# Attention over 1,601 keys: the key pieces are squared by ScalarE from PSUM, the norms' fold moves one slot back, and VectorE forms the keys' low part

## The edit

ScalarE squares each key piece out of the PSUM bank right after it has copied it, so the bank and ScalarE are held until the square is written; the square waits until VectorE has summed the square two pieces before. VectorE forms `kT_lo` behind the slot's second scaling of scores. The sums of the third and fourth piece move to slots 0 and 1 of the next step; fold, mean and the turning of the norms move one slot back each (to slots 1, 1 and 3), and GpSimd's power to slot 2.

```diff
-    SUM_AT = {3: 0, 5: 1, 6: 2}
+
+    SUM_AT = {3: (2, 0), 5: (2, 1), 0: (1, 2), 1: (1, 3)}
+    FOLD_AT = 1
...
-            def squares(b, h, g):
-
-                a, z = CHUNKS[g]
-                pool.wait_ge(kT_raw_ready, at(b, h, 2, NC, g + 1))
-
-                wait_from(pool, k_summed, at(b, h, 2, NC, g - 1))
-                pool.tensor_tensor(k_sq[:, g % 2, 0:z - a], kT_raw[:, g % 2, 0:z - a], kT_raw[:, g % 2, 0:z - a],
-                                   ALU.mult).then_inc(k_squared, 1)
-
-            def split_keys(b, h, g):
-
-                a, z = CHUNKS[g]
-                pool.wait_ge(kT_hi_ready, at(b, h, 2, NC, g + 1))
-                pool.tensor_tensor(kT_lo[:, h % 2, a:z], kT_raw[:, g % 2, 0:z - a], kT_hi[:, h % 2, a:z],
-                                   ALU.subtract).then_inc(kT_lo_ready, 1)
-
...
-                    if norm and j == 1:
+                    if norm and j == FOLD_AT + 1:
                         inverse_norms(b, h)
-                    if project and j in KEY_AT:
-                        squares(b, h, KEY_AT[j])
-                        split_keys(b, h, KEY_AT[j])
...
                 act.wait_ge(kT_ready, at(b, h, 2, NC, g + 1))
 
-                wait_from(act, k_squared, at(b, h, 2, NC, g - 1))
                 wait_from(act, kT_lo_ready, at(b, h, 2, NC, g - 1))
                 act.activation(kT_raw[:, g % 2, 0:z - a], kT_ps[:, 0:z - a], ACT.Copy).then_inc(kT_raw_ready, 1)
+
+                wait_from(act, k_summed, at(b, h, 2, NC, g - 1))
+                act.activation(k_sq[:, g % 2, 0:z - a], kT_ps[:, 0:z - a], ACT.Square).then_inc(k_squared, 1)
...
+
+            def keys_lo(b, h, g):
+
+                a, z = CHUNKS[g]
+                dve.wait_ge(kT_hi_ready, at(b, h, 2, NC, g + 1))
+                dve.tensor_tensor(kT_lo[:, h % 2, a:z], kT_raw[:, g % 2, 0:z - a], kT_hi[:, h % 2, a:z],
+                                  ALU.subtract).then_inc(kT_lo_ready, 1)
...
                     if scores and j in SCORES:
                         scale_scores(b, h, *SCORES[j][0])
-                    if norm and j == 0:
-                        sum_squares(b, h, 1, NC - 1)
+                    if j in SUM_AT and SUM_AT[j][0] == 1 and norm:
+                        sum_squares(b, h, *SUM_AT[j])
                     if project and j in KEY_AT:
                         keys_hi(b, h, KEY_AT[j])
                     if project and j in VALUE_AT[h % 2]:
                         values_lo(b, h, VALUE_AT[h % 2][j])
-                    if norm and j == 2:
+                    if norm and j == FOLD_AT + 2:
                         turn_norms(b, h)
                     if scores and j in SCORES:
                         scale_scores(b, h, *SCORES[j][1])
-                    if norm and j == 0:
+                    if project and j in KEY_AT:
+                        keys_lo(b, h, KEY_AT[j])
+                    if norm and j == FOLD_AT:
                         mean_squares(b, h)
...
-                    if project and j in SUM_AT:
-                        sum_squares(b, h, 2, SUM_AT[j])
+                    if j in SUM_AT and SUM_AT[j][0] == 2 and project:
+                        sum_squares(b, h, *SUM_AT[j])
...
                 wait_from(pe, kT_raw_ready, at(b, h, 2, NC, g))
+                wait_from(pe, k_squared, at(b, h, 2, NC, g))
...
-                wait_from(pe, s_copied, at(b, h, 0, NSC, 0))
+                wait_from(pe, s_copied, at(b, h, 0, NSC, 2 * FOLD_AT))
...
-                if norm and n == 3:
+                if norm and n == 2 * FOLD_AT + 3:
                     pe.wait_ge(k_ms_ready, at(b, h, 1, Q32, Q32))
...
-                    if norm and j == 0:
+                    if norm and j == FOLD_AT:
                         fold_sums(b, h)
```

## The program it belongs to

```python
def rms_norm(x, w, eps=EPS):
    xf = x.astype(jnp.float32)
    var = jnp.mean(xf * xf, axis=-1, keepdims=True)
    return w * (xf * jax.lax.rsqrt(var + eps)).astype(x.dtype)
...
q = (hidden_states @ Wq).reshape(B, S, N_HEADS, HEAD_DIM)
k = (encoder_hidden_states @ Wk).reshape(B, S_enc, N_KV_HEADS, HEAD_DIM)
v = (encoder_hidden_states @ Wv).reshape(B, S_enc, N_KV_HEADS, HEAD_DIM)
q = rms_norm(q, q_norm_w)
k = rms_norm(k, k_norm_w)
...
scores = jnp.einsum('bqhd,bkhd->bhqk', q, k) * scale
probs = jax.nn.softmax(scores, axis=-1)
out = jnp.einsum('bhqk,bkhd->bqhd', probs, v)
```

## Baseline

| | |
|---|---|
| time, median of 3 runs | 3859.49 us (3855.47 to 3860.98) |
| the profiled execution's own time, and its span | 3848.29 us, 3846.5 us |
| granted TensorE clock, mean share of full speed | 0.944 |
| busy in the span: TensorE matmul, weight load | 3316.2 us (86%), 3143.2 us (82%) |
| VectorE, ScalarE, GpSimd | 2471.2 us (64%), 1880.4 us (49%), 1997.2 us (52%) |
| GpSimd: squares, keys' low part, norms' power | 484.6 us, 497.5 us, 310.9 us |
| ScalarE: copy of the key pieces (`kT_raw`) | 251.2 us in 512, mean 491 ns |
| VectorE: rounding of the key pieces (`kT_hi`) | 255.5 us in 512, mean 499 ns |

### Profiler output for the unedited kernel

One profiled execution on the slowest core, in us unless ns is written; L12 is line 12 of the kernel. 1 busy time (PEld: TensorE's weight loads), 2 busy tenths in 40 slices (PEclk: granted clock), 3 DMA queues, 4 the chain that ended last, 5 costly groups with the idle time before them and its releaser, 6 DMA issues. The chain is left out here.

```text
span 3846.5 us, 82732 instructions
## 1 busy us (share of the span) xinstructions
PE 3316.2 (86%) x22408; PEld 3143.2 (82%) x22408; DVE 2471.2 (64%) x6787; ACT 1880.4 (49%) x3584; POOL 1997.2 (52%) x1719
## 2 busy tenths in 40 slices
PE   7689999999999999999999999999999985875264
PEld 5489999989999999999999999999999984764254
DVE  7567777777777777777777777777777763554122
ACT  5445555555555555555555555555555552221132
POOL 1465555555555555555555555555555532264686
PEclk9899999999999999999999999999999997887687
DMA  3312222222222222222222222222222217230488
GB/s 122 133 65 71 70 71 78 71 76 80 70 70 70 73 76 71 75 70 70 70 72 77 71 70 70 70 70 70 75 76 70 70 50 172 64 68 12 109 197 198
DMA packets 299195, 315.43 MB, mean 82 GB/s; under 512 B 132976, under 2 KB 250608, under 8 KB 298736
## 3 DMA queue, kind: packets, MB, share of 16 engines
q1 hardware_dynamic: 282608, 296.64, 26.0%
q0 software_dynamic: 16384, 16.89, 2.5%
HBM read 261.43 MB, written 52.04 MB: 81 GB/s over the span
## 5 line engine op out<-in xcount | busy, mean ns | idle before, releaser
L672 POOL TENSOR_TENSOR attn_k_sq<-attn_kT_raw 128x416 f32<-128x416 f32 (+1 forms) x512 | 484.6, 947 | 782.7 <-ACT attn_kT_raw L742 605.3
L1006 PE MATMUL attn_o_ps<-attn_pT,attn_v_hi 128*128 128x256 f32 (+1 forms) x3328 | 653.7, 288 | 92.9 <-DVE attn_oT L852 91.4
L769 ACT ACTIVATE attn_pT<-attn_pT 128x512 fp32r<-128x512 f32 (+1 forms) x896 | 504.6, 563 | 441.3 <-PE attn_pT L989 435.0
L1006 PEld LDWEIGHTS attn_o_ps<-attn_pT,attn_v_hi 128*128 128x128 f32 (+1 forms) x3328 | 560.8, 191 | 117.0 <-DVE attn_pT L882 87.0
L867 DVE CUSTOM_DVE_ANT_0 attn_probs<-attn_s,attn_krb 128x416 f32<-128x416 f32 (+1 forms) x1024 | 576.7, 563 | 88.3 <-PE attn_s L975 83.9
L731 ACT ACTIVATE attn_probs<-attn_probs,attn_shift,attn_rqb 128x801 f32<-128x801 f32 (+1 forms) x512 | 540.3, 1055 | 146.1 <-DVE attn_shift L908 138.4
L882 DVE TENSOR_TENSOR attn_pT<-attn_pT 128x512 fp32r<-128x512 f32 (+1 forms) x896 | 570.1, 636 | 58.7 <-ACT attn_pT L769 50.2
L686 POOL TENSOR_TENSOR attn_k_r<-attn_k_ms,attn_neg_half 128x13 f32<-128x13 f32 x128 | 310.9, 2429 | 563.8 <-DVE attn_k_ms L815 563.8
L753 ACT ACTIVATE attn_v_hi<-attn_v 128x512 fp32r<-128x512 f32 (+1 forms) x448 | 253.8, 567 | 601.8 <-PE attn_v L953 593.1
L831 DVE TENSOR_TENSOR attn_v_lo<-attn_v,attn_v_hi 128x512 fp32r<-128x512 f32 (+1 forms) x448 | 291.0, 650 | 377.0 <-ACT attn_v_hi L753 375.5
L989 PE MATMUL attn_pT<-attn_ident,attn_probs 128*128 128x128 f32 (+1 forms) x3328 | 514.6, 274 | 0.0
(11 more groups left out here) (199 smaller groups left out, 6569.1 us busy)
## 6 DMA issues: line engine op xcount, KB each, us to landing
attn_krb<-scratch_krow SPq DMA_DIRECT2D x256, 416.0 KB, 5.0
attn_c_raw<-ctxT SPq DMA_DIRECT2D x32, 1602.0 KB, 7.1
scratch_qT<-query_qw SPq DMA_DIRECT2D x16, 1024.0 KB, 4.4
attn_q_raw<-scratch_qT SPq DMA_DIRECT2D x32, 512.0 KB, 3.3
attn_rden_b<-scratch_rden SPq DMA_DIRECT2D x128, 128.0 KB, 4.6
scratch_oT<-attn_oT SPq DMA_DIRECT2D x128, 128.0 KB, 1.7
rec_oT<-scratch_oT SPq DMA_DIRECT2D x32, 512.0 KB, 7.0
scratch_krow<-attn_k_rT SPq DMA_DIRECT2D x512, 1.6 KB
```

Source lines behind the costliest of these rows:

```text
L672: pool.tensor_tensor(k_sq[:, g % 2, 0:z - a], kT_raw[:, g % 2, 0:z - a], kT_raw[:, g % 2, 0:z - a], ALU.mult).then_inc(k_squared, 1)
L769: act.activation(pT[:rows, bank, 0:n, 0], pT_ps[bank][:rows, 0:n], ACT.Copy).then_inc(pT_hi_ready, 1)
L1006: last = pe.matmul(o_ps[:], v[:n, hh // 2, t, head], pT[:n, bank, i, low], start=t == 0 and n3 == 0, stop=t == NT - 1 and n3 == 2)
```

## On the chip

The kernel now needs 6.0% more time.

The changed kernel took 4091.40 us (4088.48 to 4092.63), the kernel before 3858.48 us beside it: a ratio of 1.0603, with a 95% interval of 1.0585 to 1.0621. That is 233 us, or 1.8 us in each of 128 steps. All of it lies in the attention stage, whose last product with the values starts at 3414.2 us instead of 3177.2. (So the stretch from 400 to 3200 us of the kernel before reaches some 20 us past the stage; times of a whole step are therefore taken from 400 to 3100 us.)

The account below looks back on a forecast made before the run. In the attention stage TensorE was taken as nearly always busy, its waits for block sums and oT setting the effect: 0.45 + 1.4 - 0.35 = 1.5 us a step, 192 us over 128 steps, 4052 us; predicted 4050, range 3930 to 4150.

Parts of the forecast that it names:

- The main step: Slot 5: the last square waits for the second piece's sum, ScalarE stands some 1.4 us, pT and oT come later.
- the late oT: Attention stage: low pT and oT come 2 to 3 us later, counted as 1.4 us a step on TensorE.
- the longer held PSUM bank: Third projection: a square of about 0.49 us behind the second piece's copy makes TensorE stand about 0.45 us.
- gain from the later fold: Fold one slot later: at most 0.7 us a step, half counted, 0.35 us, as VectorE's last sum moves to slot 1.
- ScalarE's whole stand: Slot 5: ScalarE stands some 1.4 us behind VectorE's rounding, subtraction and sum; 1.4 us a step counted on TensorE.
- 0.9 us of room in every second step: oT in even steps can come about 0.9 us later without a wait; odd steps have no room.
- the slot-5 chain: VectorE before the last square: rounding 0.34 us, new subtraction about 0.45 us, second piece's sum 0.60 us.
- The strongest way to the other side: Delays vanish in slots 0 to 2, VectorE runs freer of GpSimd: 88 us fold gain, 3770 us; chance of faster 0.11.

## Review

### Why the prediction was right

4050 us was forecast and 4091.40 us measured, slower as said and inside the range of 3930 to 4150. The main step held: ScalarE stands for a sum, and oT comes late. The sizes did not all hold, and the close sum is partly luck. Per step, the forecast counted 1.4 us on TensorE for the late oT, 0.45 us for the longer held PSUM bank and 0.35 us of gain from the later fold, 1.5 us in all. In the idle time between TensorE's weight loads, which with their busy time makes up the step, these were 1.12 us, 0.64 us and 0.06 us of gain, with 0.12 us before the scores that had no term: 1.83 us in all. One cost was counted too high, one too low, and a gain was counted that hardly came.

**The main cause is that ScalarE stands in slot 5.** The last piece's square waits until VectorE has summed the second piece's, and VectorE does that behind the rounding and the subtraction of the last piece. ScalarE stood 173.9 us for it in 112 steps, 1.55 us each (1.4 us was forecast), and pT, oT and TensorE's next product with the values came later: TensorE's wait for oT went from 0.73 to 1.58 us a step, and its idle time before these products from 0.86 to 1.98 us. With that sum moved one slot ahead and nothing else changed, ScalarE's wait was gone, this idle time was back at 0.95 us, and the kernel took 3920.33 us, so 171 of the 233 us hang on the place of the sum. Of these, 132 us are that idle time; some 51 us are shorter weight loads at a granted clock of 1.00 instead of 0.98, whose cause is open, and new waits take a little back. The kernel before had a clock of 0.98 too, so the clock is no part of the loss itself. An earlier sum is also worth 0.5 to 0.9% when GpSimd squares, against 4.4% here.

**The forecast put ScalarE's whole stand down to TensorE.** Its 1.4 us is the length of the stand; that oT would come 2 to 3 us later, with 0.9 us of room in every second step, was said but not worked into it. In a step with room oT came 1.69 us later, and TensorE waited 0.64 us for it. So the delay was shorter than said, and the room took up a part.

**The squares as such cost next to nothing on balance.** With the later fold and the sum in slot 4, the squares on GpSimd gave a ratio to the kernel before of 0.9964 (0.9951 to 0.9976), on ScalarE 0.9979 (0.9968 to 0.9990). So 192 us of added busy time on ScalarE are not the cause; where it stands is.

**The longer held PSUM bank was forecast at 0.45 us a step, and in TensorE's idle time that is what it costs.** The forecast added a whole square behind the copy that frees the bank. Between the two kernels just named, TensorE's idle time before the key projections differs by 0.45 us a step, and the even balance comes from shorter stops elsewhere. In the kernel after it is 0.64 us more than before, and the wait for the square that the profile names, 0.33 us, shows only half of that. The forecast saw the third projection alone; most of the named wait is before the fourth. That the subtraction, which stands ahead of the shift in VectorE's order, delays exponentials and copies and so adds to this is in line with ScalarE's wait for the shift (124.4 us without it, 161.5 us with it), but this was not tried alone.

**The fold's later slot was counted as a gain of 0.35 us a step, and it is a loss.** Moved alone, the fold made the kernel 0.55% slower (ratio 1.0055), 19 us. The step that failed: the forecast saw that the last piece's sum goes to slot 1 with the fold, behind another scaling, and took half of the wait to be covered all the same. The wait for the block sums only fell from 82.1 to 70.5 us, and TensorE waited 26.7 us for scaled scores and 11.5 us more for oT, which had no term. With the second piece's sum in slot 4 as well the ratio is 0.9964, so the arrangement can gain a little, though far less than was counted.

**VectorE's subtraction was priced only inside the slot-5 chain.** It takes 0.53 us on the last piece (0.45 us was the estimate), and it stands on VectorE in three other slots too. With no wait on ScalarE, adding it takes the ratio from 0.9979 to 1.0159, 1.8% or some 70 us, and the plain time by 53 us; with the squares on GpSimd it took the time from 3880.44 to 3928.96 us on one chip, 49 us. The prediction had no term for that. The Trainium skill's page "VectorE: DVE Perf Modes", in its section on the TRN2 errata, gives (N+151)/0.96 ns for an fp32 `tensor_tensor` add; taken over to the subtraction that is 526 ns as an estimate for 354 elements, and the trace agrees, with a mean of 528 ns.

In a row, each part as it comes on top of the ones before: fold and sums, with the sum in slot 4, -0.4%; squares on ScalarE +0.2%; subtraction on VectorE +1.8%; sum back in slot 5 behind the subtraction, with ScalarE standing for it, +4.4%; together 6.0%. They add up by construction, and the parts depend on the order: before the sum moves to slot 4, taking the subtraction away returns 3.2%.

The strongest way to the other side, that idle time in slots 0 to 2 takes up the delays and 3770 us remain, failed on its first half already: the delay reaches oT in slot 6, and TensorE needs oT in slot 0. Its gain of 88 us was the whole wait for the block sums, twice what the forecast itself counted for the fold, and the fold alone gained nothing.

### What to carry to other kernels

When an operation moves to another engine, its waits move with it: before, the wait for the buffer stood on GpSimd for 1.4 us a step, and no wait of TensorE named GpSimd; in ScalarE's queue a copy that TensorE needed stood behind it. So look at which wait an operation has in the trace of before, what stands behind it in the new queue, and whether the operation that ends the wait itself needs something from that queue. A sum one slot earlier is to be weighed together with the move (one more buffer would be another way, and was not tried), and each part is best timed alone: here the most innocent part, the later fold, was a loss by itself. And a list of waits can miss a stop: here half of what the held bank cost showed only as idle time between weight loads.

### What the runs showed of the hardware

Some of VectorE's operations between SBUF tiles took longer with GpSimd at work beside them. The rounding of a key piece, 128x416 and then 128x354, in the kernel before and after:

```profile
L798 DVE CAST attn_kT_hi<-attn_kT_raw 128x416 fp32r<-128x416 f32 x354 | 158.9, 449 | 130.4 <-ACT attn_kT_raw L742 128.9 <-issue 1.5
...
L798 DVE CAST attn_kT_hi<-attn_kT_raw 128x354 fp32r<-128x354 f32 x118 | 76.4, 648 | 91.1 <-ACT attn_kT_raw L742 91.1
```
```profile
L783 DVE CAST attn_kT_hi<-attn_kT_raw 128x416 fp32r<-128x416 f32 x335 | 122.0, 364 | 116.7 <-ACT attn_kT_raw L724 116.7
...
L783 DVE CAST attn_kT_hi<-attn_kT_raw 128x354 fp32r<-128x354 f32 x112 | 45.1, 403 | 45.7 <-ACT attn_kT_raw L724 38.4
```

The mean fell from 449 to 364 ns and from 648 to 403 ns. With only the subtraction left on GpSimd it was 369 and 403 ns. The means hide that most roundings did not change: the median of all of them is 376 ns in the kernel before and 377 ns after. A few were held up. Two cases, a rounding of the kernel before and a subtraction of the kernel after, each with the GpSimd operation that was under way:

```profile
1553.58 1.99 POOL L658 TENSOR_TENSOR attn_c_lo<-attn_c_raw,attn_c_hi 128x832 fp32r<-128x832 f32 x1
1554.50 1.30 DVE L798 CAST attn_kT_hi<-attn_kT_raw 128x416 fp32r<-128x416 f32 x1 [0.52 <-ACT attn_kT_raw L742]
...
1545.16 1.98 POOL L660 TENSOR_TENSOR attn_c_lo<-attn_c_raw,attn_c_hi 128x832 fp32r<-128x832 f32 x1 [5.47 <-ACT attn_c_hi L703]
1546.41 1.18 DVE L789 TENSOR_TENSOR attn_kT_lo<-attn_kT_raw,attn_kT_hi 128x416 fp32r<-128x416 f32 x1
```

The rounding took 1.30 us instead of 0.38 us and ended 0.23 us after GpSimd's operation; the subtraction took 1.18 us instead of 0.59 us and ended 0.45 us after it. Over all steps the subtraction on 416 elements had a mean of 634 ns with the squares on ScalarE, and 847 ns with the squares on GpSimd. The Trainium skill's page "SBUF — State Buffer", section "SBUF: two separate sides", says that VectorE and GpSimd share a pair of ports under an exclusive lock, so that the one that comes second is held until the first is done, and that a VectorE operation with two SBUF inputs is concerned only where GpSimd reads SBUF. The two cases agree with that, though no run here shows the lock itself. For an operation with one input, as the rounding is, the page names a 2-port mode as the condition, and no run here shows its mode. Relief of this kind was real and small: VectorE took on subtractions of 311 us and its busy time rose by 204 us, but the subtraction still made the kernel slower.
